# Attention on eight cores: weighted sums in runs, a pool of seven PSUM banks, key terms of 32 rows

**Profile.** The page is one execution under the profiler, slowest core; times in us unless marked ns, Lnnn a source line. Parts: engine busy times, 40 slices in busy tenths (PEclk is TensorE's granted clock), DMA queues, the critical chain, the costliest instruction groups (busy, mean ns, idle before and its releaser), DMA issues.

```text
span 162.3 us, 3601 instructions; the slowest of 8 cores (156.9 to 162.3 us)
## 1 busy us (share of the span) xinstructions
PE 138.0 (85%) x1288; PEld 89.0 (55%) x1288; DVE 83.6 (52%) x247; ACT 81.4 (50%) x188; POOL 53.1 (33%) x110
## 2 busy tenths in 40 slices
PE   6925987699896599997999999989999976799960
PEld 2404453467663287554575566554456642799960
DVE  0066199864797755675846783720003346361222
ACT  1506323634670028874586489398666730185330
POOL 8933120020060000079963856102334605000001
PEclk9995699659999559999999999999999999699996
DMA  4999995220027975399200000000000000000001
GB/s 74 95 255 287 250 116 71 49 52 4 0 53 113 127 139 59 123 267 312 80 4 0 4 2 4 0 2 4 0 4 0 4 4 0 0 0 0 4 0 32
DMA packets 5922, 10.53 MB, mean 65 GB/s; under 512 B 785, under 2 KB 2322, under 8 KB 5714
## 3 DMA queue, kind: packets, MB, share of 16 engines
q1 hardware_dynamic: 5906, 10.30, 31.5%
HBM read 7.02 MB, written 0.13 MB: 44 GB/s over the span
## 4 chain that ended last, share of the span: by engine, by line
PE 44%; issue 16%; DMA 12%; SPq 9%; DVE 8%; POOL 5%; ACT 4%; POOLq 0%; ACTq 0%
PE PS L583 13%; PE PS L598 12%; SPq L451 8%; PE PS L560 6%; DMA X<-in_x 6%; DMA w<-in_w 3%; DMA KP<-Klow 3%; PE PS L498 3%; DVE K L891 3%; POOL w_low L840 2%; PE PS L490 1%; PE PS L508 1%; PE PS L517 1%; PE PS L568 1%; PE PS L605 1%
## 5 line engine op out<-in xcount | busy, mean ns | idle before, releaser
L740 ACT ACTIVATE PR<-PS 128x512 f32<-128x512 f32 (+3 forms) x96 | 42.3, 477 | 18.3 <-PE PS L598 9.3
L931 DVE TENSOR_REDUCE mpart<-PS 128x1 f32<-128x1024 f32 (+3 forms) x40 | 35.5, 901 | 17.9 <-PE PS L560 17.9
L583 PE MATMUL PS<-QB,KP 128*128 128x512 f32 (+3 forms) x96 | 37.5, 402 | 0.3 <-ACT PR L740 0.3
L560 PE MATMUL PS<-KP,QB 128*128 128x512 f32 (+1 forms) x80 | 27.5, 433 | 3.9 <-DVE mpart L931 1.9
L598 PE MATMUL PS<-PR,V 128*9 128x128 f32 (+7 forms) x768 | 28.4, 243 | 1.2 <-POOL PR L819 1.2
L819 POOL TENSOR_SCALAR_AFFINE_SELECT PR<-PR 128x64 f32<-128x64 f32 x64 | 15.6, 255 | 26.7 <-ACT PR L740 25.4
L583 PEld LDWEIGHTS PS<-QB,KP 128*128 128x128 f32 x96 | 17.6, 187 | 11.5 <-issue 5.6
L598 PEld LDWEIGHTS PS<-PR,V 128*9 128x9 f32 x768 | 11.9, 89 | 15.7 <-issue 13.4
L560 PEld LDWEIGHTS PS<-KP,QB 128*128 128x128 f32 x80 | 14.7, 207 | 9.1 <-issue 7.9
L482 PE MATMUL PS<-warm 128*128 128x512 bf16 x44 | 13.0, 461 | 1.4 <-POOL warm L793 1.4
L938 DVE CUSTOM_DVE_ANT_0 junk<-PS,mask 128x256 bf16<-128x256 f32 x32 | 13.3, 416 | 0.5 <-PE PS L560 0.5
(11 more groups left out here) (120 smaller groups left out, 204.4 us busy)
## 6 DMA issues: line engine op xcount, KB each, us to landing
h<-in_h SPq DMA_DIRECT2D x2, 1024.0 KB, 11.1
X<-in_x SPq DMA_DIRECT2D x4, 256.0 KB, 9.6
cos<-in_cos SPq DMA_DIRECT2D x4, 256.0 KB, 10.6
sin<-in_sin SPq DMA_DIRECT2D x4, 256.0 KB, 11.0
KP<-Khigh SPq DMA_DIRECT2D x8, 128.0 KB, 4.6
KP<-plain SPq DMA_DIRECT2D x2, 384.0 KB, 15.5
KP<-Khigh SPq DMA_DIRECT2D x8, 64.0 KB, 2.3
KP<-Klow SPq DMA_DIRECT2D x4, 128.0 KB, 4.5
```

Of the source, the lines that this page charges most:

```text
L560: last = nc.tensor.matmul(PS[:, b, 0:cols], QB[:, g, 2 * t:2 * t + 2, :, :].rearrange("p b h i -> p (b h i)"), KP[:, g, k + i * CH:k + i * ...
L583: nc.tensor.matmul(PS[:, SBANK + s % SRING, 0:HG * n], KP[:, g, kt * P:(kt + 1) * P], queries, start=True, stop=True).then_inc(st_ready, 1)
L740: nc.scalar.activation(PR[:, s % PRING, :, P - n:P].rearrange("p h (b i) -> p b h i", i=STEP), PS[:, SBANK + s % SRING, 0:HG * n].rearrang ...
L931: last = nc.vector.tensor_reduce(mpart[:, u, at, k // PIECE:k // PIECE + 1], tile[:, 0:plain], AX.X, ALU.max)
```

**Starting point.**

| what | before |
|---|---|
| time, median of 3 runs | 171.34 us (164.09 to 172.03) |
| profiled execution: its time, span of its slowest core | 164.09 us, 162.3 us |
| spans of the eight cores, mean granted clocks | 156.9 to 162.3 us, 0.917 to 0.944 |
| PE busy | 138.0 us (85%) |
| DVE busy | 83.6 us (52%) |
| ACT busy | 81.4 us (50%) |
| POOL busy | 53.1 us (33%) |
| weighted sums L598 on PE, x768 (eight to a step) | 28.4 us |
| scores L583 on PE, x96 | 37.5 us |
| exponents L740 on ACT, x96 | 42.3 us |
| chain that ended last | PE 44%, issue 16%, DMA 12%, SPq 9%, DVE 8% |

**Task.**

```python
x = x + layernorm(attention(layernorm(x)))        # x: 2048 tokens x 128
x = x + layernorm(ffn(layernorm(x)))

def attention(x):                                  # 16 heads of 8 features
    q, k, v = x @ Wq.T + bq, x @ Wk.T + bk, x @ Wv.T + bv
    q, k = rope(q), rope(k)
    scores = q @ k.T / sqrt(8) + causal
    return (softmax(scores) @ v) @ Wo.T + bo

def ffn(x):                                        # 128 -> 512 -> 512 -> 512 -> 128
    h = silu(x @ w1 * s1) * (x @ w2 * s2)
    h = gelu(h @ h1 * t1)
    h = gelu(h @ h2 * t2)
    return h @ w3 * s3
```

**Modification.**

- The scheduler has new costs for every task, and a rule for TensorE: when five weighted sums are ready they go in one run, and a run goes on while the next is ready.
- One pool of seven banks takes all tiles, scores and key projections among them; bank 7 stays for the weighted sums. At most four banks hold tiles whose maximum is still to be taken.
- The contraction rows are four terms of 32 rows (all four heads), where they were two halves of four terms of 16. A keys' move is 3 DMAs where it was 6; one group's queries take 8 small matmuls where they took 4, and fill all rows; the negative maximum is one row and one copy.
- The spare rows of the keys are filled with ones by ACT (groups 2, 3) and DVE (group 1) where two DMAs did it, and several memsets go from POOL to DVE.
- The units with j = 0 of groups 0, 1, 2 come first. The low part of all four chunks is made on DVE.
- The selection matrices on ACT are tasks of the schedule. Warm-up matmuls are placed in planned gaps. Weights are loaded without a wait for the keys' moves, but for w3.

```diff
-HALF = P // 2
-TERM = 2 * D
-TERMS = HALF // TERM
+TERM = HG * D
+TERMS = P // TERM
...
-LAST_ROW = HALF + TERM * 2 + 1
+LAST_ROW = TERM * SPARE + 1
...
-SRING = 3
+RING = 7
...
-ORDER = [(0, 0), (0, 1), (1, 1), (2, 1), (3, 1), (1, 0), (2, 0), (3, 0)]
+ORDER = [(0, 0), (1, 0), (2, 0), (0, 1), (1, 1), (2, 1), (3, 1), (3, 0)]
...
-VECTOR_TILES = TPC // 2
-VECTOR_LOWS = (0, 1)
-LATER = {("vproj", 0): pieces(0)[-1], ("vproj", 1): pieces(0)[-1], ("vproj", 2): pieces(1)[-1],
-         ("vproj", 3): pieces(1)[-1], ("qspread", 0, 1): pieces(3)[0], ("qspread", 1, 1): pieces(2)[0]}
+VECTOR_TILES = 2
+VECTOR_LOWS = (0, 1, 2, 3)
+BATCH = 5
+HELD = 4
...
+    def seats(key, soon):
+
+        count, best = tasks[key][4], None
+        for b in range(RING - count + 1):
+            before = list(dict.fromkeys(o for o in occupant[b:b + count] if o))
+            done = [read(o) for o in before]
+            if None in done:
+                continue
+            done = max(done, default=0.0)
+            beside = [q for q in (b - 1, b + 1) if count == 1 and 0 <= q < RING]
+            spoilt = sum(1 for q in beside if not occupant[q] or (read(occupant[q]) or 1e9) <= soon)
+            choice = (max(done + 0.24, soon), spoilt, -done)
+            if best is None or choice < best[0]:
+                best = (choice, list(range(b, b + count)), before, done)
+        if best and key[0] == "max":
+            held = sorted(read(o) or 1e9 for o in occupant if o and o[0] == "max")
+            over = len(held) + count - HELD
+            if over > 0:
+                if held[over - 1] > 1e8:
+                    return None
+                best = best[:3] + (max(best[3], held[over - 1]),)
+        return best
+
+    def earliest(key):
+        engine, banks = tasks[key][0], tasks[key][4]
+        at = ready_at(key)
+        if at is None:
+            return None
+        if banks:
+            found = seats(key, max(clock["pe"], at + 0.24))
+            if found is None:
+                return None
+            at = max(at, found[3])
+        if engine != "pe":
+            return max(clock[engine], at + 0.03)
+        if key[0] == "pv":
+            return max(clock["pe"] + (0.1 if mode == "full" else 0), at + 0.14)
+        return max(clock["pe"] + (0.21 if mode == "pv" else 0), at + 0.24)
+
+    def summable(soon):
+
+        n = 0
+        while n < BATCH:
+            done = end.get(("exp", sums + n))
+            if done is None or done > soon + 0.3 + 0.2 * n or ("select", sums + n) in left:
+                break
+            n += 1
+        return n
+
+    def chosen(engine, found):
+        def first(among, slack):
+            soon = min(at for at, _ in among)
+            return min((f for f in among if f[0] <= soon + slack), key=lambda f: urgency[f[1]])
+
+        if engine != "pe":
+            return first(found, 0.1)
+        soon = min(at for at, _ in found)
+        ready = [f for f in found if f[1][0] == "pv" and f[0] <= soon + 0.35]
+        others = [f for f in found if f[1][0] != "pv"]
+        if ready and mode == "pv" and ready[0][0] <= clock["pe"] + 0.12:
+            return ready[0]
+        if not others:
+            return first(found, 0.1)
+        if ready and summable(soon) >= BATCH:
+            return ready[0]
+        other = first(others, 0.1)
+        return ready[0] if ready and other[0] > ready[0][0] + 0.1 else other
...
+FILLERS = {}
+_at = 1.5
+for _e in ORDERS["pe"]:
+    if STARTS[_e] < STARTS["pv", 0] and STARTS[_e] - _at > 0.5:
+        FILLERS[_e] = int((STARTS[_e] - _at - 0.2) / (0.29 if _e == ORDERS["pe"][0] else 0.23))
+    _at = STARTS[_e] + 0.4 if _e[0] == "max" else ENDS[_e] - 0.15
+FILLERS["turn2", 0] = 14
...
-            sp.wait_ge(plain_set, 1)
-            for half in range(2):
-                at = HALF * half + TERM * SPARE
-                sp.dma_start(KP[at:at + TERM, 1:G, :].rearrange("p g (r n) -> p (g r) n", n=CH).bitcast(f32),
-                             plain[at:at + TERM, :].unsqueeze(1).broadcast_to([TERM, (G - 1) * NCH, CH]).bitcast(f32)
-                             ).then_inc(filled, 16)
             for n, (g, at, size) in enumerate(SPREADS):
                 cols = slice(at, at + size)
                 for c in range(at // CH, (at + size) // CH):
                     sp.wait_ge(k_high, nth("khigh", c))
                     sp.wait_ge(k_low[c], 1)
-                for half in range(2):
-                    src = slice(2 * TERM * g + TERM * half, 2 * TERM * g + TERM * (half + 1))
-                    for term, part in ((0, Khigh), (1, Khigh), (3, Klow)):
-                        dst = slice(HALF * half + TERM * term, HALF * half + TERM * (term + 1))
-                        sp.dma_start(KP[dst, g, cols].bitcast(f32), part[src, cols].bitcast(f32)
-                                     ).then_inc(kp_loaded[n], 16)
-            sp.wait_ge(filled, 32)
-            for moved in kp_loaded:
-                sp.wait_ge(moved, 6 * 16)
+                src = slice(TERM * g, TERM * (g + 1))
+                for term, part in ((0, Khigh), (1, Khigh), (3, Klow)):
+                    sp.dma_start(KP[TERM * term:TERM * (term + 1), g, cols].bitcast(f32), part[src, cols].bitcast(f32)
+                                 ).then_inc(kp_loaded[n], 16)
             for dst, src, done in ((w12[:, :, :].rearrange("p a n -> p (a n)"), w12_in, w12_loaded),
                                    (h1[:, :, :], h1_in.rearrange("(k p) n -> p k n", p=P), h1_loaded),
                                    (h2[:, :, :], h2_in.rearrange("(k p) n -> p k n", p=P), h2_loaded),
-                                   (w3[:, :, :], w3_in.rearrange("(k p) n -> p k n", p=P), w3_loaded),
                                    (own[:, :, :], own_in.rearrange("(j p) f -> p j f", p=P), own_loaded),
                                    (wo[:, :], wo_in, tail_loaded),
                                    (bo[:, :], bo_in, tail_loaded),
                                    (s3[:, :], s3_in.broadcast_to([P, C]), tail_loaded)):
                 sp.dma_start(dst, src).then_inc(done, 16)
+            for moved in kp_loaded:
+                sp.wait_ge(moved, 3 * 16)
+            sp.wait_ge(v_set, NCH)
+            sp.wait_ge(k_set, NCH)
+            sp.dma_start(w3[:, :, :], w3_in.rearrange("(k p) n -> p k n", p=P)).then_inc(w3_loaded, 16)
...
             def kproj(k):
                 pe.wait_ge(xt_copied, nth("xt", k))
-                if k > 1:
-                    pe.wait_ge(k_turned, nth("kturn", k - 2))
+                claim("kproj", k)
...
             def qspread(j, n):
-                pe.wait_ge(select_set, 1)
+                pe.wait_ge(selects_set, 4)
                 pe.wait_ge(q_split, nth("qturn", j))
                 claim("qspread", j, n)
                 for i in range(2):
-                    out = PS[:, bank("qspread", j, n), 2 * i * P:2 * (i + 1) * P].rearrange("p (b h q) -> p h b q", h=2, q=STEP)
-                    for head in range(2):
+                    out = PS[:, bank("qspread", j, n) + i, :].rearrange("p (b h q) -> p h b q", h=HG, q=STEP)
+                    for head in range(HG):
                         for part, q in enumerate((Qhigh, Qlow)):
-                            last = nc.tensor.matmul(out[:, head, :, :], qsel[:, part, head, 2 * n + i, :],
+                            last = nc.tensor.matmul(out[:, head, :, :], qsel[:, part, 2 * n + i, head, :],
...
-                    pe.wait_ge(filled, 32)
+                    pe.wait_ge(kp_ones, G - 1)
                     for n, (of, at, size) in enumerate(SPREADS):
                         if of == g and at < k + keys:
-                            pe.wait_ge(kp_loaded[n], 6 * 16)
+                            pe.wait_ge(kp_loaded[n], 3 * 16)
...
             def scores(s):
                 u, g, j, kt = STEPS[s]
-                if s == 0:
-                    for k in range(NCH):
-                        pe.wait_ge(k_turned, nth("kturn", k))
                 if s == FIRST_STEP[u]:
                     pe.wait_ge(neg_set, nth("negset", u))
-                if s >= SRING:
-                    pe.wait_ge(exp_done, s - SRING + 1)
+                claim("st", s)
                 n = P - first_query(s)
                 queries = QB[:, g, BLOCKS * (j + 1) - n // STEP:BLOCKS * (j + 1), :, :].rearrange("p b h i -> p (b h i)")
-                nc.tensor.matmul(PS[:, SBANK + s % SRING, 0:HG * n], KP[:, g, kt * P:(kt + 1) * P], queries,
+                nc.tensor.matmul(PS[:, bank("st", s), 0:HG * n], KP[:, g, kt * P:(kt + 1) * P], queries,
...
-            warm_up(26)
             for e in ORDERS["pe"]:
-                if e == ("kproj", 0):
-                    warm_up(4)
-                if e == ("turn2", 0):
-                    warm_up(14)
+                warm_up(FILLERS.get(e, 0))
...
+            def selects(n):
+                act.wait_ge(select_zero, 2 if n else 1)
+                if n == 0:
+                    for part, term in ((0, 0), (0, 1), (1, 3)):
```

(175 more changed lines are left out.)

136 lines of the change are left out of this document (27 added, 109 removed).

**Effect.** New time over old: 0.878, so faster.

| | before | after |
|---|---|---|
| ratio of times, 95% interval | 1 | 0.878 [0.873, 0.884] |
| profiled execution, span of its slowest core | 164.09 us, 162.3 us | 143.26 us, 141.5 us |
| median of all executions | 164.09 us (13) | 147.36 us (12; 143.0 to 151.13) |

The change took 12% off, some 20 us.

A forecast was written before the change was run, and what follows sets the result against it. The prediction took TensorE's order to set the end of attention, from about 60 to 130 us. From the profiled 164 us: 164 - 13 - 4 + 2 + 1 = 150 us, with 143 to 158 in 8 of 10 cases.

The forecast's parts named there:

- The main term: TensorE in attention: fewer turns between weighted sums and full tiles, 13 us less, all on the chain.
- The price of a turn: TensorE in attention: a pair of turns, to a weighted sum and back, costs 0.10 + 0.20 = 0.30 us.
- the price of a tile in a row: TensorE: two tiles of 512 columns behind one another take 0.47 us, 0.235 each, against 0.43 us behind a lone sum.
- The count: TensorE after 60 us: an estimated 68 runs of weighted sums become some 25, 43 fewer.
- The beginning: From 50 to 60 us: half the keys' moves, no fill on the queue and short units first start exponents sooner, 4 us less.
- shared banks: Strongest opposing case, 165 us: in seven shared banks a late reader blocks scores; with held-back sums, saved turns return as waits.
- The terms against it: Losses set against the gain: 2 us for the queries' small matmuls and about 1 us for ScalarE.
- The queries' small matmuls: Queries take twice the small matmuls: an estimated 1 us a time in four places, of which 2 us count.
- ScalarE as the next limit: Attention: a full exponent takes 0.58 us against TensorE's 0.47 for a pair without turns, taking back about 1 us.
- The feed-forward part stays: Feed-forward part, after attention: claimed to stay as it was, with no term in the sum.

**Why the prediction was right, and which of its terms were off.**

The forecast was 150 us (143 to 158) and clearly faster; the kernel took 143.0 to 144.6 us, only just inside the range at its fast edge. The sum foresaw 14 us of gain, and about 20 came. The main term, the turns on TensorE, had its cause, count and price right; the other terms were off, and their errors partly cancel.

**The main cause: fewer turns on TensorE, with room in PSUM for them.** A weighted sum uses weights of nine columns in four column groups, a score or maxima tile the full 128. Before, they alternated (0.34 + 0.43 = 0.77 us from one sum to the next with 512 columns of scores between), now they come in 27 runs instead of 71. When the changed kernel was given 74 runs again, with beginning, banks, rows and order of units left as changed, it took 163.1 us, the whole gain gone; of this 5.4 us are waits of TensorE ahead of sums that were sent too soon. The price of a turn, from full tiles to a sum and back, was forecast as 0.30 us from the chain of waits, and three measurements stand around it: 0.25 us by 65 extra small matmuls with full weights, each placed inside a run of sums instead of between two full tiles (162.6 against 146.1 us on one core), 0.36 us by the busy time of the changed kernel with lone sums again (16.9 us for 47), 0.25 us by that of the old kernel with runs (9.4 us for 37). The forecast had read the price of a tile in a row, 0.235 us, from two maxima tiles; four tiles of scores in a row take 0.23 us each. The count was forecast as 43 fewer and is 44. So this term, 13 us, was right: 44 turns at 0.25 to 0.36 us are 11 to 16 us. The Trainium skill's page "TensorEngine Tiling (Array Packing)", section "Tiling Modes", says: "Changing tiling mode (not just tile) drains the TensorE". The trace agrees as far as it goes: sums that follow one another take 0.24 us, and 0.565 us with a small full tile between them; that it is a drain which takes the time is not shown by a run here.

**The beginning: the step that was mis-sized, and its reason was partly wrong.** The forecast took 4 us, since with half the moves of keys the exponents would start sooner. They did not: the first scores moved from 42.1 to 45.4 us. Nor was it the moves that TensorE stood still for between 50 and 60 us before: its 3.2 us of gaps there all end, by the profile, with VectorE's work on the maxima, as in these two lines of its timeline.

```profile
51.02 0.70 PE L560 MATMUL PS<-KP,QB 128*128 128x512 f32 x2 [0.90 <-DVE mpart L931]
...
56.94 1.19 PE L560 MATMUL PS<-KP,QB 128*128 128x512 f32 x2 [0.98 <-DVE mpart L931]
```

What came instead of an earlier start is that little stands still after it: from 42 to 60 us TensorE was busy 13.8 us at a granted clock of 0.82, and is busy 17.6 us at 1.00. By 60 us ScalarE had done 8 exponents before and 20 after, with TensorE's granted clock at 1.00 from 50 to 60 us instead of 0.68. From 60 us to the last copy of a unit's output it took 71.1 us for the 88 steps left, 0.81 each, and takes 47.6 us for 76, 0.63 each. The 23.5 us between these two stretches divide into 12 steps x 0.81 = 10 us of a better position at 60 us, and 76 x 0.18 = 14 us of a faster pace; this is arithmetic on the traces, and steps differ in size. It is not a gain of the beginning alone either: with lone sums again the changed kernel had done 13 exponents by 60 us and went on at 0.84 us a step, (129.9 - 60) / 83. The order of units alone is worth 2 to 3 us (144.9 to 146.7 us with the old one).

**What the forecast did not have: the parts need one another.** Runs alone in the old kernel brought 3.3 us (159.3 to 159.5 against 162.5 to 163.0), the rest with lone sums nothing, both together 20. In the old kernel with runs TensorE waited 4.3 us for GpSimd, which had the split of late weights ahead of the selections, and its granted clock was 0.85 to 0.86 from 66 to 90 us. And with the rest changed but the banks divided, three for scores and key projections and four for all else, it took 153.3 to 154.6 us, 10 us more: VectorE and TensorE waited in turn for maxima tiles. The forecast named shared banks only as a danger. How the remaining difference divides between the moves of keys by DMA, their rows, and the other changes of the beginning was not tried, so that part of the gain stays open.

**The terms against it.** The queries' small matmuls were forecast as 1 us more a time, 2 us counting. They take 1.73 to 1.99 us a time against about 0.86, as forecast, but all four times stand in the chain between 31 and 44 us, so about 4 us count. Before, two of the four came behind the first scores; that all 7.4 us now come ahead of them is more than the 3.3 us by which these are later. ScalarE as the next limit was put at 1 us. It works 9.32 of 10 us from 90 to 100 us, but the chain there is TensorE's nearly throughout, and no run put a price on it.

**"The feed-forward part stays" was wrong by 2.7 us.** From the last copy of a unit's output to the first feed-forward matmul it takes 12.2 us where it took 8.1. Two things fill it. The output of the last long unit is now copied at 104.8 us, 2.8 us ahead of that of the last short one (before, 12.2 us ahead), so both output projections with their layer norms come at the end, and the first warm-up matmul behind them starts at 113.4 us, 5.8 us after the last copy; before, it was at 133.4 us, 2.4 us after. And the 14 warm-up matmuls ahead of the second transpose of x run at a granted clock of 0.56 (113.3 to 118.8 us), 0.43 us apart; before, at 1.00, 0.23 us apart. Ahead of them, from 108 to 113.3 us, TensorE is busy only 2.3 of 5.3 us. These are the lines of TensorE and VectorE in the changed kernel's timeline:

```profile
113.14 0.45 PE L665 MATMUL PS<-pack,yn 128*128 128x128 f32 x1 [1.72 <-DVE yn L1018]
...
113.38 5.57 PE L527 MATMUL PS<-warm 128*128 128x512 bf16 x14
...
115.01 1.28 DVE L1018 TENSOR_SCALAR yn<-own,mv,rstd 128x128 f32<-128x128 f32 x1
...
118.78 0.27 PE L665 MATMUL PS<-pack,yn 128*128 128x128 f32 x1
```

yn, the normalised rows of that tile, is ready at 116.3 us, and its transpose starts at 118.8 us, behind the warm-ups: 2.5 us of filler on the critical path. Against that the feed-forward part runs at a clock of 1.00 from 120 to 130 us and is 1.4 us shorter; before, its first 3.1 us had a clock of 0.51 and its matmuls there were 0.42 us long, and now they are 0.28. No run tried it with fewer warm-ups.

**What to carry to other kernels.**

Where matmuls of narrow column groups alternate with full ones on a busy TensorE, price the turn from the chain of waits (lone against in a row) and put the narrow ones in runs. Then see that each other engine has buffers and work to last through a run: one pool of banks in place of fixed shares was worth 10 us here, and in the old kernel with runs TensorE waited 4.3 us at once for selections that stood on GpSimd behind the split of late weights. Filler matmuls that are meant to keep the clock up need a look at each change of what is before them, since at the lower clock they take longer (0.43 us against 0.23 here) and can become the wait.

**What the runs showed that was not expected.**

A full tile of only 64 columns, which between two full tiles mostly holds the next one up by 0.03 us, costs 0.25 us more of the whole time when it stands between two weighted sums.
